# The first graph layer's loop in a four-layer kernel: new places for its side work, products five steps behind

### Which function is being tuned?

```python
def _L0_gnn_ref(x, H, adj, nhid, W, W_ind, a_node, a_gn, a_ge, fcW, fcb, av):
    h = x @ W
    s = leaky_relu(h @ a_node, 0.2)
    alpha = softmax(where(H.T[None] > 0, s[:, None, :], -1e9), axis=-1)
    agg = einsum('ben,bnf->bef', alpha, h)
    beta = sigmoid((h @ a_gn)[:, None, :] + (agg @ a_ge)[:, :, None])
    all_he = elu(beta[..., None] * h[:, None] + (1 - beta[..., None]) * agg[:, :, None, :])
    deg = maximum(adj.sum(-1), 1.0)[:, None]
    industry = einsum('nm,bmf->bnf', adj / deg, x @ W_ind)
    he = elu(agg)
    def attn_scores(f): return tanh(f @ fcW + fcb) @ av
    se = attn_scores(he)
    coefs1 = softmax(where(H[None] > 0, se[:, None, :], -1e9), axis=-1)
    g = einsum('bne,benf->bnf', coefs1, all_he)
    pair = stack([industry, g], axis=2)
    coefs2 = softmax(attn_scores(pair), axis=-1)
    return einsum('bnk,bnkf->bnf', coefs2, pair)
# 8 batches, 1024 nodes, 64 features, 64 hyperedges
x = layernorm(x + _L0_gnn_ref(x, ...))   # the layer that the change touches
x = layernorm(x + _L1_gnn_ref(x, ...))   # 8 attention heads and an output head
x = layernorm(x + _L2_gnn_ref(x, ...))   # attention over a threshold of adj
x = layernorm(x + _L3_gnn_ref(x, ...))   # three steps over adj
```

### What does the change do?

The loads of the transposed adjacency signal two semaphores, for tiles 0 to 3 and for 4 to 7. TensorE sums the degrees in steps 1 and 2 (before: 2 to 4), transposes the coefficients in step 3 (before: 2), splits the `sums` otherwise and places the industry branch's last two parts ahead of the step's coefficient spread. The scaling of the coefficients by their reciprocal weight goes from GpSimd to VectorE. The product of pair j is taken in step j + 5 (before: j + 4), its spread in step j + 4 (before: j + 3). The turns of pairs 0 to 30 start in step 11 as before, but go by 2, 1, 2, 1 a step (before: two a step for six steps, then one). On ScalarE the side copies go one or two steps earlier; on VectorE two small groups move behind the step's product. The first hunk, which only names the new semaphore `adjT_late`, is left out here.

```diff
@@ -202,6 +202,8 @@
         by_vector = [PAIRS - 1]
         by_pool = [s for s in range(PAIRS) if s not in by_vector]
         FIRST_TURN = RING - 1
+        LAG = 5
+        TURN_LAG = LAG
 
         def joined(eng, s):
             if s in by_vector:
@@ -257,13 +259,10 @@
 
             pool.wait_ge(S["h_in"], 16)
             for t in range(NT):
-                pool.dma_start(k.adjT[:, t, :], a["adjT"][tile(t), :]).then_inc(S["adjT_in"], 16)
+                pool.dma_start(k.adjT[:, t, :], a["adjT"][tile(t), :]).then_inc(S["adjT_in" if t < 4 else "adjT_late"], 16)
             for t in range(NT):
                 pool.dma_start(k.mask[:, t, :], a["adj"][tile(t), :]).then_inc(S["adj_in"], 16)
 
-            pool.wait_ge(S["rweight_done"], 1)
-            pool.tensor_tensor(coef_rows[:, :, :], coef_rows[:, :, :], rweight[:, :].unsqueeze(2).broadcast_to([128, NT, EDGES]),
-                               ALU.mult).then_inc(S["coef_done"], 1)
             for s in by_pool:
                 ys = y[s % RING][:, :]
                 pool.wait_ge(S["e_done"], s + 1)
@@ -388,44 +387,55 @@
                 last = pe.matmul(beta_ps[0][:, ch], sel[:, 0, :, :].rearrange("p a c -> p (a c)"), beta[:, ch], start=True, stop=True)
             last.then_inc(S["beta_f"], 1)
             pe.wait_ge(S["lg_done"], 1)
-            for s in range(PAIRS + 5):
+            def turns_by(s):
+                return max(0, min(PAIRS - 1, s - TURN_LAG, (3 * (s - FIRST_TURN) + 4) // 2))
+
+            for s in range(PAIRS + LAG + 1):
                 if s + 1 < PAIRS:
                     wait(pe, S["y_done"], s)
                     spread(beta_ps[(s + 1) % 2], s + 1, beta, S["beta_f"])
+                if s == 1:
+                    pe.wait_ge(S["v_lo"], 1)
+                    pe.wait_ge(S["adjT_in"], 16 * 4)
+                    degrees(0, range(4))
+                    degrees(1, range(4))
                 if s == 2:
+                    pe.wait_ge(S["adjT_late"], 16 * (NT - 4))
+                    degrees(0, range(4, NT))
+                    degrees(1, range(4, NT)).then_inc(S["deg_f"], 1)
+                if s == 3:
                     pe.wait_ge(S["coef_done"], 1)
                     pe.wait_ge(S["th_done"], 2)
                     for t in range(NT):
                         last = pe.transpose(coef_ps[0:EDGES, tile(t)], coef_rows[:, t, :], k.ident[:, :])
                     last.then_inc(S["coefT_f"], 1)
-                    pe.wait_ge(S["ones_set"], 2)
-                    pe.wait_ge(S["v_lo"], 1)
-                    pe.wait_ge(S["adjT_in"], 16 * NT)
-                    degrees(0, range(5))
-                if s == 3:
-                    degrees(0, range(5, NT))
-                    degrees(1, range(3))
-                if s == 4:
-                    degrees(1, range(3, NT)).then_inc(S["deg_f"], 1)
                 if s == 5:
                     pe.wait_ge(S["deg_row_done"], 1)
                     for t in range(NT):
                         last = pe.transpose(g_ps[:, t:t + 1], deg_row[0:1, tile(t)], k.ident[0:1, 0:1])
                     last.then_inc(S["degT_f"], 1)
-                    pe.wait_ge(S["v_lo"], 1)
-                    sums(1, range(6))
+                    sums(1, range(4))
                 if s == 6:
-                    sums(1, range(6, NT)).then_inc(S["sums_f"], 1)
+                    sums(1, range(4, NT)).then_inc(S["sums_f"], 1)
                     pe.wait_ge(S["deg_least"], 1)
-                    sums(0, range(4))
+                    sums(0, range(2))
                 if s == 7:
-                    sums(0, range(4, NT)).then_inc(S["sums_f"], 1)
+                    sums(0, range(2, NT)).then_inc(S["sums_f"], 1)
                 if s == 8:
                     pe.wait_ge(S["sums_done"], 2)
                     for t in range(NT):
                         last = pe.matmul(g_ps[:, F * t:F * t + F], sums_sb[:, tile(t)], k.two[:, :], start=True, stop=True)
                     last.then_inc(S["sumsT_f"], 1)
-                j = s - 3
+                if s == 9:
+                    pe.wait_ge(S["ind_done"], 1)
+                    for t in range(NT):
+                        last = pe.transpose(g_ps[0:F, tile(t)], ind_rows[:, t, :], k.ident[:, :])
+                    last.then_inc(S["indT_f"], 1)
+                if s == 10:
+                    pe.wait_ge(S["indT_done"], 2)
+                    for ch in HALVES:
+                        pe.matmul(g_ps[:, ch], fcW[0:F, :], indT[:, ch], start=True, stop=True).then_inc(S["ui_f"], 1)
+                j = s - LAG + 1
                 if 0 <= j < PAIRS:
                     if j == 0:
                         pe.wait_ge(S["coef_lo"], 1)
@@ -436,31 +446,19 @@
                     else:
                         pe.wait_ge(S["part_done"], j - 1)
                     spread(coef_target(j), j, coef, S["coef_f"])
-                j = s - FIRST_TURN
-                if j >= 0:
-                    for i in ([2 * j, 2 * j + 1] if j < 6 else [s - 5]):
-                        if i < PAIRS - 1:
-                            if i == 0:
-                                pe.wait_ge(S["ti_done"], 2)
-                            pe.wait_ge(S["part_done"], i + 1)
-                            turn(i, 0)
-                            turn(i, 1).then_inc(S["turned"], 1)
-                if s == 9:
-                    pe.wait_ge(S["ind_done"], 1)
-                    for t in range(NT):
-                        last = pe.transpose(g_ps[0:F, tile(t)], ind_rows[:, t, :], k.ident[:, :])
-                    last.then_inc(S["indT_f"], 1)
-                if s == 10:
-                    pe.wait_ge(S["indT_done"], 2)
-                    for ch in HALVES:
-                        pe.matmul(g_ps[:, ch], fcW[0:F, :], indT[:, ch], start=True, stop=True).then_inc(S["ui_f"], 1)
+                for i in range(turns_by(s - 1), turns_by(s)):
+                    if i == 0:
+                        pe.wait_ge(S["ti_done"], 2)
+                    pe.wait_ge(S["part_done"], i + 1)
+                    turn(i, 0)
+                    turn(i, 1).then_inc(S["turned"], 1)
                 if 17 <= s < 17 + NT:
                     t = s - 17
                     pe.wait_ge(S["rest_done"], 1)
                     pe.wait_ge(S["both_set"], 2)
                     pe.matmul(g_ps[:, 128 * t:128 * t + F], rest[:, tile(t)], agg_both[:, :], start=False, stop=False,
                               skip_group_check=True)
-                if s == PAIRS + 2:
+                if s == PAIRS + LAG - 2:
                     pe.wait_ge(S["part_done"], PAIRS - 4)
                     pe.wait_ge(S["kept_done"], 1)
                     for t in range(NT):
@@ -550,18 +548,18 @@
                 if s == 2:
                     act.wait_ge(S["coefT_f"], 1)
                     act.activation(coef[0:64, :], coef_ps[0:EDGES, :], ACT.Copy).then_inc(S["coef_hi"], 1)
-                if s == 4:
+                if s == 2:
                     act.wait_ge(S["deg_f"], 1)
                     act.activation(deg_row, g_ps[0:1, :], ACT.Copy).then_inc(S["deg_row_done"], 1)
-                if s in (6, 7):
-                    ch = HALVES[7 - s]
-                    act.wait_ge(S["sums_f"], s - 5)
+                if s in (5, 6):
+                    ch = HALVES[6 - s]
+                    act.wait_ge(S["sums_f"], s - 4)
                     act.activation(sums_sb[:, ch], g_ps[:, ch], ACT.Copy).then_inc(S["sums_done"], 1)
                 for n, ch in enumerate(HALVES):
-                    if s == 9:
+                    if s == 8:
                         act.wait_ge(S["indT_f"], 1)
                         act.activation(indT[:, ch], g_ps[0:F, ch], ACT.Copy).then_inc(S["indT_done"], 1)
-                    if s == 10:
+                    if s == 9:
                         act.wait_ge(S["ui_f"], n + 1)
                         act.activation(ti[:, ch], g_ps[:, ch], ACT.Tanh, bias=fcb).then_inc(S["ti_done"], 1)
                     if s == 12:
@@ -673,7 +671,7 @@
                               mask_ne[:, :, :], ALU.add).then_inc(S["lg_done"], 1)
             dve.wait_ge(S["agg_parts"], 1)
 
-            for s in range(PAIRS + 4):
+            for s in range(PAIRS + LAG):
                 if s < PAIRS:
                     wait(dve, S["turned"], s - RING + 1)
                     dve.wait_ge(S["beta_f"], s + 1)
@@ -690,24 +688,17 @@
                     dve.reduce_sum(weight[:, :], coef_rows[:, :, :], axis=AX_X).then_inc(S["weight_done"], 1)
                     dve.wait_ge(S["weight_done"], 1)
                     dve.reciprocal(rweight[:, :], weight[:, :]).then_inc(S["rweight_done"], 1)
+                    dve.wait_ge(S["rweight_done"], 1)
+                    dve.tensor_tensor(coef_rows[:, :, :], coef_rows[:, :, :], rweight[:, :].unsqueeze(2).broadcast_to([128, NT, EDGES]),
+                                      ALU.mult).then_inc(S["coef_done"], 1)
                 if s == 4:
                     dve.wait_ge(S["coef_hi"], 1)
```

(24 more changed lines are left out.)

### What did one profiled run look like?

One profiled execution on the slowest core, in us unless ns is written; L12 is line 12 of the kernel. 1 busy time (PEld: TensorE's weight loads), 2 busy tenths in 40 slices (PEclk: granted clock), 3 DMA queues, 4 the chain that ended last, 5 costly groups with the idle time before them and its releaser, 6 DMA issues. The chain is left out here.

```text
span 463.3 us, 6455 instructions; the slowest of 8 cores (462.0 to 463.3 us)
## 1 busy us (share of the span) xinstructions
PE 413.8 (89%) x2227; PEld 317.3 (68%) x2229; DVE 362.1 (78%) x581; ACT 326.2 (70%) x509; POOL 213.6 (46%) x179
## 2 busy tenths in 40 slices
PE   7968889989979999999999999999999886893993
PEld 5535577767856778878787878878857665632772
DVE  6868878999758989899998989899756867836212
ACT  4587888899548888788787878788845951872221
POOL 3568899997134134434444434444407004362001
PEclk9979999999979999999999999999999997997898
DMA  5996300000000211210001222101000000000000
GB/s 102 283 201 117 80 3 1 0 1 0 2 0 0 25 24 23 25 23 23 21 7 22 23 25 24 23 24 24 2 0 1 1 0 2 0 1 1 0 1 23
DMA packets 13955, 13.43 MB, mean 29 GB/s; under 512 B 8482, under 2 KB 9698, under 8 KB 13922
## 3 DMA queue, kind: packets, MB, share of 16 engines
q1 hardware_dynamic: 11618, 6.72, 8.9%
q0 software_dynamic: 2304, 6.29, 6.2%
HBM read 14.82 MB, written 0.29 MB: 33 GB/s over the span
## 5 line engine op out<-in xcount | busy, mean ns | idle before, releaser
L1087 DVE TENSOR_TENSOR heads_PTl<-heads_T_ps,heads_PTh 128x512 fp32r<-128x512 f32 x128 | 83.8, 688 | 10.1 <-ACT heads_PTh L982 10.1
L1082 DVE CUSTOM_DVE_ANT_0 heads_neg<-layer_S_ps,program_mask 128x1024 f32<-128x1024 f32 x64 | 77.8, 1220 | 9.9 <-PE layer_S_ps L884 9.2
L982 ACT ACTIVATE heads_PTh<-heads_T_ps 128x512 fp32r<-128x512 f32 x128 | 69.2, 589 | 22.1 <-PE heads_T_ps L896 21.9
L991 ACT ACTIVATE heads_P<-heads_neg,heads_nmax 128x1024 f32<-128x1024 f32 x64 | 74.0, 1157 | 12.9 <-DVE heads_nmax L1082 10.6
L270 POOL TENSOR_TENSOR first_y<-first_y,first_e 128x1024 f32<-128x1024 f32 x31 | 73.5, 2401 | 4.4 <-ACT first_e L546 3.9
L884 PE MATMUL layer_S_ps<-heads_x_cols,heads_y_st 128*128 128x512 f32 x256 | 70.7, 399 | 3.3 <-DVE heads_y_st L1045 2.6
L896 PE MATMUL heads_T_ps<-program_ident,heads_P 128*128 128x128 f32 x512 | 68.4, 274 | 1.9 <-DVE heads_PTl L1087 1.9
L896 PEld LDWEIGHTS heads_T_ps<-program_ident,heads_P 128*128 128x128 f32 x512 | 59.4, 141 | 12.8 <-DVE heads_PTl L1087 4.9
L884 PEld LDWEIGHTS layer_S_ps<-heads_x_cols,heads_y_st 128*128 128x128 f32 x256 | 47.1, 188 | 18.6 <-DVE heads_y_st L1045 5.6
L907 PE MATMUL heads_O_ps<-heads_PTh,heads_x_rows 128*128 128x512 f32 x128 | 56.6, 442 | 0.0
L907 PE MATMUL heads_O_ps<-heads_PTl,heads_x_rows 128*128 128x512 f32 x128 | 50.6, 395 | 0.0
(11 more groups left out here) (387 smaller groups left out, 779.6 us busy)
## 6 DMA issues: line engine op xcount, KB each, us to landing
program_adjT<-in_adjT_dram POOLq DMA_DIRECT2D x8, 512.0 KB, 10.2
heads_rB<-row_dram SPq DMA_DIRECT2D x14, 256.0 KB, 4.6
program_mask<-in_adj_dram POOLq DMA_DIRECT2D x8, 256.0 KB, 18.7
program_wT<-in_WhT_dram SPq DMA_DIRECT2D x2, 256.0 KB
program_w_twice<-in_L_gnn_Wh_dram SPq DMA_DIRECT2D x2, 256.0 KB
program_x<-in_x_dram SPq DMA_DIRECT2D x1, 256.0 KB, 3.7
first_y<-in_HT_dram SPq DMA_DIRECT2D x1, 256.0 KB, 5.3
first_y<-in_xT_dram SPq DMA_DIRECT2D x1, 256.0 KB, 6.4
```

The lines of the kernel that those rows point to most:

```text
L982: act.activation(PTh[n % 4][:, :], t_bank(t_item(n // 8, n % 8))[:, :], ACT.Copy).then_inc(pt_hi, 1)
L991: act.activation(P[c % 2][:, i % 4, :], neg[i % 2][:, :], ACT.Exp, bias=nmax[:, i % 2, :], scale=-1.0, accum_out=den[c % 2][:, i % 4:i % 4 ...
L1082: dve.tensor_tensor_reduce(neg[i % 2][:, :], S_ps[r % 2][:, :], k.mask[:, i, :], -1.0, 3.0e38, ALU.add, ALU.min, nmax[:, i % 2, :]).then_i ...
L1087: dve.tensor_tensor(PTl[n % 4][:, :], t_bank(t_item(n // 8, n % 8))[:, :], PTh[n % 4][:, :].bitcast(F32), ALU.subtract).then_inc(pt_lo, 1)
```

### What were the times without the change?

| what | value |
|---|---|
| time, median of 3 runs (range) | 465.23 us (464.86 to 466.03) |
| span of the profiled execution, slowest core | 463.3 us |
| spans of the 8 cores | 462.0 to 463.3 us |
| TensorE (PE) busy | 413.8 us, 89% of the span |
| VectorE (DVE) busy | 362.1 us, 78% |
| ScalarE (ACT) busy | 326.2 us, 70% |
| GpSimd (POOL) busy | 213.6 us, 46% |
| L270, additions on GpSimd | 31, mean 2401 ns, 73.5 us |
| L680, y on VectorE | 32, mean 1276 ns, 40.7 us |
| L715, products with `coef_ps` on VectorE | 28, mean 1213 ns, 34.0 us |

### Did it help?

Run time went up by 0.87%.

The changed kernel took 470.03 us (median of 6 runs), the kernel before 465.13 us beside it. The ratio is 1.0087, 95% interval 1.0066 to 1.0107: slower by 0.9%, about 4 us. The profiled execution has a span of 469.6 us; before it was 463.3 us.

What follows compares the result with a forecast made beforehand. The prediction held GpSimd and VectorE nearly level in the loop. GpSimd ending about 3.5 us earlier, plus a possible 2 us from VectorE trailing less, gave a likeliest sum of 4.7 us: 460.5 us, range 457.3 to 464.3.

Steps and rivals of the forecast that it cites:

- Adjacency tiles that land as late as 27.7 us: Degrees in steps 1 and 2 wait for these loads at half clock, delaying beta spreads: 467 us; slower by over 0.3%, 0.08.
- GpSimd's end comes 3.5 us earlier: In the loop, GpSimd starts up to 2.57 us earlier and gaps close, less new early gaps; it ends about 3.5 us earlier.
- ScalarE's two copies back to back give about 2.8 us of new gaps early on GpSimd: After ScalarE's third exp, coefficient and degree copies make the fourth about 2 us later; GpSimd idles, about 2.8 us of gaps.
- The first turn comes sooner: Industry branch ends some steps' work earlier, shortening VectorE's 2.60 us wait and GpSimd's 1.32 us gap.
- The scaling costs VectorE 0.7 us, in slack: Early in the loop, VectorE pays about 0.7 us for scaling the coefficients while it has slack.
- VectorE's 3.77 us wait goes: VectorE's 3.77 us idle time, for a beta spread queued behind coefficient transposes and degrees, was the slack for the scaling.
- Turns by 2, 1, 2, 1 need 2.2 us a step instead of 2.7 and close gaps: TensorE's steps with turns and spreads drop to about 2.2 us; GpSimd's three 0.3 to 0.4 us gaps at 74-80 us go.
- Products a step later let VectorE trail GpSimd by two products, 2 us more: At the loop's end VectorE may trail by two products instead of four operations, 2 us more if it keeps up.
- What follows the loop starts with the last turns, so all of this reaches the end: Behind the loop, the rest starts with the last turns, so the whole gain reaches the kernel's end.

### Why was the prediction wrong?

The forecast was 460.5 us, 4.7 us faster, by GpSimd's end coming earlier. The measured time is 0.9% slower, about 4 us. The main cause, with about half of the loss, is that the degree sums moved ahead of the landing of the adjacency on some cores, a wait that the sum of the prediction put at nothing. On the late core of the profiled run TensorE waits 3.34 us in step 2 of the loop and loses its full clock, and the core ends 5.1 us after the next (469.6 against 464.5 us); the slowest of eight cores is the time. With the degrees computed from a tile that needs no load, and nothing else changed, the ratio to the kernel before was 1.0045 (466.8 us) against 1.0087, and the median of the slowest cores fell from 467.6 to 465.1 us. With the early degrees as the only change to the kernel before, late cores came as well (469.1 us, 3.29 us of wait). The other half has nothing to do with late cores: GpSimd's gain did not reach the loop's end, because VectorE did not keep up. The scaling of the coefficients, moved to VectorE, costs the loop 1.6 to 1.7 us when cores of equal granted clock are compared; at a clock of 0.89 over 24 to 54 us the changed loop takes 95.9 us, the one before 94.1 to 94.4, and the changed one with ready data and the scaling on GpSimd 94.2.

Point by point:

- *"Adjacency tiles that land as late as 27.7 us", told as the strongest way to a slower kernel, 467 us, with 0.08 for slower.* The mechanism was right; it was missing from the sum, and its size and its chance were too small. 27.7 us was the start of the last issue plus the longest landing time on one core of one execution. The other cores of the same trace say more: 14.3 + 14.7 = 29.0 us on core 2, 13.6 + 14.9 = 28.5 on core 7. In the kernel before TensorE first read the adjacency at 29.3 to 30.1 us, on core 2 at 29.6, 0.6 us behind that sum; the change puts the wait at 26.9 us. In the changed kernel's profiled run four of eight cores waited in step 2, for 0.87, 1.56, 1.62 and 3.34 us. The first three lost nothing visible and kept their full clock at least to 35 us; the fourth lost 5.6 us in the loop, with the clock at 0.50 over 30 to 36 us. So there the loss was more than the wait.

- *GpSimd's end comes 3.5 us earlier, by a start up to 2.57 us earlier and closed gaps, and the loop's end with it.* This is the step of the sum that failed on the cores without a late load. The start came earlier as forecast, and the additions ended 1.6 us earlier (108.59 against 110.15 us on core 2), but the operation that needs VectorE's last result came 0.8 us later, of which 0.5 us was there at the loop's start. GpSimd and VectorE are level, and work taken from GpSimd and given to VectorE did not pay. With the degrees from ready data and the scaling back on GpSimd the kernel took 465.9 us against 466.8 with it on VectorE, and its loop took 92.2, 92.8 and 94.2 us at a clock of 1.00, 0.94 and 0.89 against 93.8, 94.4 and 95.9.

- *ScalarE's two copies back to back give about 2.8 us of new gaps early on GpSimd.* About right: 3.15 us in three gaps on core 2. But only the last, of 1.59 us, stands behind the copies; the second, of 1.29 us, stands behind VectorE's y.

- *The first turn comes sooner.* Right: VectorE's wait before it fell from 2.59 to 1.70 us and GpSimd's gap from 1.35 to 0.31 (core 2).

- *The scaling costs VectorE 0.7 us, in slack.* It took 1.50 us, held up by the addition that runs on GpSimd at that moment, and the loop had no slack for it.

- *VectorE's 3.77 us wait goes.* It went. On the same core VectorE's idle time between 22.2 and 116.5 us fell by only 1.3 us, from 12.6 to 11.3, and its busy time rose by 1.3 us.

- *Turns by 2, 1, 2, 1 need 2.2 us a step instead of 2.7 and close gaps.* The steps did not get shorter: on core 2 the beta spreads behind the double turns start at 63.25, 68.76, 74.50 and 80.24 us, 2.8 us a step. Each double turn stands ahead of the next beta spread, and the single ones between them do not make up for it: VectorE has four waits of 0.78, 0.78, 1.01 and 1.00 us against five of 0.78, 0.26, 0.43, 0.27 and 0.42. GpSimd's three gaps went, but one of 0.94 us came at 84.69 us. With two turns a step put back, in the kernel that has the degrees from ready data and the scaling on GpSimd, the time was 465.0 us against 465.9.

- *Products a step later let VectorE trail GpSimd by two products, 2 us more.* VectorE trails by more, not less: 8.2 us from the last addition to the share against 5.8. With the lag put back to four, in the kernel with the degrees from ready data and the scaling on GpSimd, that stretch is 5.8 us again, the additions end later, and the time is no lower (466.6 against 465.9 us; that run also has one more doubled step of turns). The lag is neither the gain that was forecast nor, as far as this run shows, the loss. The 4.7 us of the sum counted a part of these 2 us on top of the 3.5; nothing of it came.

- *What follows the loop starts with the last turns, so all of this reaches the end.* Not one for one. The rest of the kernel took 345.0 to 347.5 us on the cores of the changed kernel, against 346.4 to 346.6 before, and it was longer where TensorE's clock stood lower over the 30 us behind the loop (347.1 to 347.5 us at 0.83, 346.4 to 346.5 at 0.89, 345.0 at 0.94).

The account by ratios to the kernel before: 1.0087 as changed, 1.0045 without the waits for loads, 1.0027 with the scaling on GpSimd too, 1.0009 with the turns by two too. Only the first step is outside its interval; the other two, 0.9 us each, are read from times whose intervals overlap, supported by the length of the loop at equal clock in the traces.

What stays open: why a load lands 2.5 us later on one core than on another, what sets how long TensorE stands at half clock behind the loop, and why spans over 466 us still come with ready data, one to three in 80. The kernel before has them too, two in 144 beside the later runs, so the change need not be their origin. The one that a profile caught was at half clock before the loop; what took its clock was not tried.

### What carries over to other kernels?

Before a consumer is moved ahead, take the landing time of its load from all cores, the latest and not the median, and ask for room behind it: with eight cores the time is that of the core whose load is last, and the wait in which TensorE lost its clock was paid twice here. Compare cores of the same granted clock when a loop of two kernels is compared: here that shows 1.6 us which the medians blur. Where two engines are level, price a move on both, and follow the result to the last operation that needs them both; an engine that ends earlier proves nothing. A pattern of doubled steps must be judged by what stands behind each doubled step, not by its mean.

### What did the runs show of the hardware that was not expected?

- Two cores with the same program reached the same wait at 26.9 us, and their 4 MB of adjacency were complete at 27.8 and 30.3 us, by the end of that wait. The wait of 0.87 us left TensorE at its full clock until 36 us; behind the wait of 3.34 us it stood at 0.50 for 6 us, and again in part from 40 us (0.63 over 42 to 48 us).
- A 128x512 VectorE multiplication with two SBUF inputs took 1.50 us beside a GpSimd addition and 0.69 us for the like shape beside none; the same multiplication on GpSimd took 1.05 us.
- With the degrees early and ready, the half-clock stretch came later than before: to 36 to 42 us on six of eight cores (0.50 to 0.72 over it; before, 0.61 over 24 to 30 us on core 2), behind the wait of TensorE for the low part of the coefficients. The two cores that kept 1.00 had the shortest loops (93.8 us against 94.4 to 95.9).
- Behind the loop the clock falls again for part of 30 us, and the rest of the kernel (some 346 us) was 344 to 345 us long at a mean of 0.94 over them and 348.5 to 348.7 at 0.77.
